# Cross-attention with a block-quantized FFN on 8 cores: turns by DMA, the first bias as a product, block scales on GpSimd

### Which function is being tuned?

```python
def block_quant(v, m_bits, bk):                 # bk = 32, m_bits = 3
    vb = v.reshape(*lead, K // bk, bk)
    amax = jnp.max(jnp.abs(vb), axis=-1, keepdims=True)
    e = jnp.floor(jnp.log2(jnp.maximum(amax, 2.0 ** -126)))
    scale = jnp.exp2(e - m_bits)
    return (jnp.round(vb / scale) * scale).reshape(v.shape)

def lowprec_linear(x, w, b, m_bits, bk):
    return jnp.einsum('bsk,nk->bsn', block_quant(x), block_quant(w)) + b

def attention(q_in, ctx, mask):                 # 77 context rows, E = 512, one head
    q = q_in @ Wq.T + bq;  k = ctx @ Wk.T + bk;  v = ctx @ Wv.T + bv
    a = jnp.where(mask == 0, -jnp.inf, q @ k.T / sqrt(512))
    return softmax(a) @ v @ Wo.T + bo

x = x + attention(layernorm(x), ctx_1024, mask)            # x: (4, 2048, 512)
h = gelu(lowprec_linear(layernorm(x), w_fc, b_fc))         # hidden 2048, exact gelu
out = x + lowprec_linear(h, w_proj, b_proj)
```

### What was edited?

`x`, `hid` 0 to 5 and `wp` 1 to 3 are turned by DMA transposes that SyncE issues after its loads; `wfc`, `wp` 0, `hid` 6 and `hid` 7 stay with TensorE and ScalarE. Both FFN biases are cut into three bf16 parts, laid out as rows, and enter each bank as a product of 3 rows; `bfc`, its 1 MB load, `seed` and `prime` are gone. The block scales are found by four GpSimd operations. The w_in ring has 4 slots, the padding column of `xn` and `hid` is gone, and ScalarE issues the stores. `x` 0 and 1 come ahead of `wp` 0. The bias and column loads go first, WvT goes ahead of w_fc block 2 and WoT ahead of block 3. The filler products of `KEEP_WARM` are gone, and attention of group 0 runs as one piece.

```diff
-W_RING = 3
+W_RING = 4
 STREAM = (
-    ("wfc", 0), ("wfc", 1), ("wfc", 2), ("wfc", 3), ("wp", 0), ("x", 0), ("x", 1), ("wp", 1), ("hid", 0),
-    ("wp", 2), ("x", 2), ("hid", 1), ("wp", 3), ("x", 3), ("hid", 2), ("hid", 3), ("hid", 4),
+    ("wfc", 0), ("wfc", 1), ("wfc", 2), ("wfc", 3), ("x", 0), ("x", 1), ("wp", 0), ("wp", 1), ("hid", 0),
+    ("wp", 2), ("hid", 1), ("x", 2), ("x", 3), ("wp", 3), ("hid", 2), ("hid", 3), ("hid", 4),
     ("hid", 5), ("hid", 6), ("hid", 7),
 )
+PE_TURNED = [job for job in STREAM if job[0] == "wfc" or job in (("wp", 0), ("hid", 6), ("hid", 7))]
+DMA_TURNED = [job for job in STREAM if job not in PE_TURNED]
...
         @block.sync
+            def turn(job):
...
+                sp.wait_ge(q_done, i + 1)
+                if kind == "wp":
+                    for r in range(WIDE // E):
+                        sp.dma_start_transpose(wpT[:, n * KC:(n + 1) * KC, r * P:(r + 1) * P],
+                                               q_val[:, i % 2, r * E:(r + 1) * E]).then_inc(done, 16)
+                elif kind == "x":
+                    sp.dma_start_transpose(xqT[:, 2 * n:2 * n + 2, :, :].rearrange("p t c r -> p (t c) r"),
+                                           q_val[:, i % 2, 0:HALF]).then_inc(done, 16)
+                else:
...
+                    need(sp, proj_done, n - HQT_RING + 1)
+                    sp.dma_start_transpose(hqT[:, n % HQT_RING, :, :], q_val[:, i % 2, :]).then_inc(done, 16)
...
+            for job in DMA_TURNED:
+                turn(job)
         @block.gpsimd
+            def block_scale(job):
...
+                pool.wait_ge(q_max, i + 1)
+                need(pool, q_scale, i)
+                nc.gpsimd.tensor_scalar(q_mid[:, 0:n], upper, float(EXP_STEP), 0.5 - EXP_STEP / 2, ALU.max, ALU.add)\
+                    .then_inc(q_centred, 1)
+                pool.wait_ge(q_centred, i + 1)
+                nc.gpsimd.tensor_scalar(q_exp[:, 0:n], q_mid[:, 0:n], TO_STEPS, -TO_STEPS, ALU.add, ALU.add)\
+                    .then_inc(q_stepped, 1)
...
+                nc.gpsimd.tensor_scalar(inverse, q_exp[:, 0:n], -1.0, float(EXP_TOP), ALU.mult, ALU.add)\
+                    .then_inc(q_inverse, 1)
+                pool.wait_ge(q_inverse, i + 1)
+
+                need(pool, q_done, i - 1)
+                nc.gpsimd.tensor_copy(q_sc[:, i % 2, 0:n, :], spread(q_exp[:, 0:n], 2)).then_inc(q_scale, 1)
         @block.tensor
+            def fc(T):
...
                     for j in range(HALF // E):
                         cols = slice(u * HALF + j * E, u * HALF + (j + 1) * E)
+                        bank = fc_ps[u][:, j * E:(j + 1) * E]
+                        nc.tensor.matmul(bank, unscale_rows[:, :], bias_rows[:, cols], start=True, stop=False)
                         for c in range(KC):
...
             turn(("wfc", 3))
-            attend(0, 2)
-            attend(0, 3)
             scores(1)
-            prime()
+            ready_bank(0, 1)
+            fc(0)
+            fc(1)
+            probs_turned(1)
+            ready_bank(1, 1)
             turn(("wp", 0))
-
-            pe.wait_ge(sc_scaled, GROUPS)
-            warm(KEEP_WARM[0])
...
         @block.vector
             def block_out(job, half=None):
...
-                need(dve, turned, halves_before(i - 1) if i else 0)
+                if i >= 2 and STREAM[i - 2] in PE_TURNED:
+                    dve.wait_ge(turned, halves_through(STREAM[i - 2]))
+                elif i >= 2:
+                    dve.wait_ge(dma_turned[DMA_TURNED.index(STREAM[i - 2]) % 2], turn_count(STREAM[i - 2]))
...
-            for i in range(STEP["x", 2], len(STREAM)):
+            for i in range(STEP["x", 2], len(STREAM) - 1):
                 block_max(STREAM[i])
...
+                block_int(STREAM[i - 1])
+                block_out(STREAM[i - 1])
+            block_max(("hid", 7))
+            for T in (6, 7):
+                for half in range(2):
+                    block_int(("hid", T), half)
+                    block_out(("hid", T), half)
```

More of the change, by code:

```diff
@@ L63, with halves_before, halves_through, turn_count @@
 JOB_BANKS = 4
-AT_ONCE = 4
 LAST = 2
-KEEP_WARM = (18, 6)
 WARM = 24
-def halves_before(i):
-    return sum(HALVES[:i])
+def halves_before(job):
+    return 2 * PE_TURNED.index(job)
+def halves_through(job):
+    return halves_before(job) + 2
+def turn_count(job):
+    k = DMA_TURNED.index(job)
+    return 16 * sum(TURN_PARTS[DMA_TURNED[j]] for j in range(k % 2, k + 1, 2))
 def parts_before(i):
     return i + max(0, i - (len(STREAM) - LAST))
-def halves_through(job):
-    return halves_before(STEP[job] + 1)
 def need(eng, semaphore, count):
@@ L156, in xattn_ffn @@
         w_in = sb("w_in", [P, W_RING, WIDE], F32)
-        xn = [sb(f"xn{i}", [P, HALF // BLK, PAD], F32) for i in range(2)]
-        hid = [sb(f"hid{i}", [P, WIDE // BLK, PAD], F32) for i in range(HID_RING)]
+        xn = [sb(f"xn{i}", [P, HALF // BLK, BLK], F32) for i in range(2)]
+        hid = [sb(f"hid{i}", [P, WIDE // BLK, BLK], F32) for i in range(HID_RING)]
         q_top = sb("q_top", [P, 2, WIDE // BLK], F32)
         q_inv = sb("q_inv", [P, 2, WIDE // BLK], F32)
+        q_mid = sb("q_mid", [P, WIDE // BLK], F32)
+        q_exp = sb("q_exp", [P, WIDE // BLK], F32)
         q_sc = sb("q_sc", [P, 2, WIDE // BLK, 2], I16)
@@ L208, in xattn_ffn @@
         xn_done = sem("xn_done")
[L209 removed]
+        q_max, q_centred, q_stepped, q_inverse, q_scale, q_int, q_done = (
+            sem(n) for n in ("q_max", "q_centred", "q_stepped", "q_inverse", "q_scale", "q_int", "q_done"))
         turned, turned_out = sem("turned"), sem("turned_out")
[L211 removed]
+        dma_turned = [sem(f"dma_turned{i}") for i in range(2)]
+        fc_done, staged = sem("fc_done"), sem("staged")
         proj_seeded, proj_done, proj_out = (sem(n) for n in ("proj_seeded", "proj_done", "proj_out"))
@@ L222, in tile_of, with blocks_of @@
             return T // TILES, T % TILES
+        def blocks_of(job):
+            return (HALF if job[0] == "x" else WIDE) // BLK
         block = ctx.enter_context(nc.Block())
@@ L249, in load_rows, with bias_to_rows @@
                 sp.dma_start(mask_in[g][:, :], mask_g[g]).then_inc(mask_loaded[g], 16)
+            def bias_to_rows(r):
+                for first, n, left in ((0, HC, 0), (HC, KC, HID)):
+                    sp.dma_start(bias_rows[r:r + 1, left:left + n * P].rearrange("o (p c) -> o p c", c=n),
+                                 bias_part[:, r, first:first + n]).then_inc(bias_in, 16)
+            def turn(job):
+                kind, n = job
+                i = STEP[job]
+                done = dma_turned[DMA_TURNED.index(job) % 2]
+                sp.wait_ge(q_done, i + 1)
[7 more added lines that the diff above has]
+                else:
+                    if n == 0:
+                        sp.wait_ge(vals_done, 1)
+                    need(sp, proj_done, n - HQT_RING + 1)
+                    sp.dma_start_transpose(hqT[:, n % HQT_RING, :, :], q_val[:, i % 2, :]).then_inc(done, 16)
+            sp.dma_start(bias_rest[:, 0:HC], b_fc.rearrange("(p c) -> p c", c=HC)).then_inc(rest_in, 16)
+            sp.dma_start(bias_rest[:, HC:BIAS_COLS], b_proj.rearrange("(p c) -> p c", c=KC)).then_inc(rest_in, 16)
+            for a, b in ((bk_col, bk), (bq_col, bq), (bv_col, bv)):
+                sp.dma_start(a[:, :], b).then_inc(rows_in, 16)
             load_weights(0)
@@ L358, in _ @@
             mask_bias(0)
+            block_scale(("wfc", 2))
             scores_masked(0)
             alive(0)
+            block_scale(("wfc", 3))
+            inverse_root2(0)
+            inverse_root2(1)
+            inverse_root1(1)
             mask_bias(1)
-            inverse_root1(1)
-            inverse_root2(0)
+            block_scale(("x", 0))
+            block_scale(("x", 1))
             scores_masked(1)
-            inverse_root2(1)
+            block_scale(("wp", 0))
             alive(1)
+            block_scale(("wp", 1))
+            block_scale(("hid", 0))
+            block_scale(("wp", 2))
             inverse_root2(2)
+            block_scale(("hid", 1))
             inverse_root2(3)
+            for i in range(STEP["x", 2], len(STREAM)):
+                block_scale(STREAM[i])
         @block.scalar
@@ L394, in turn_away @@
                 kind, n = job
-                for h in range(HALVES[STEP[job]]):
-                    k = halves_before(STEP[job]) + h
+                for h in range(2):
+                    k = halves_before(job) + h
                     act.wait_ge(turned, k + 1)
@@ L511, in projected, with store @@
                     proj_seed(T + 2)
+            def store(T):
+                g, t = tile_of(T)
+                act.wait_ge(proj_out, T + 1)
+                nc.scalar.dma_start(out_g[g][:, t, :], x1[g][:, t, :]).then_inc(stored[T % 2], 16)
             act.wait_ge(const_ready, 1)
@@ L558, in _ @@
             proj_seed(1)
-            turn_away(("wp", 1))
-            gelu(2, (0,))
```

(111 more changed lines are left out.)

259 lines of the change are left out of this document (98 added, 161 removed).

### What does the profiler show before the change?

The page is one execution under the profiler, slowest core; times in us unless marked ns, Lnnn a source line. Parts: engine busy times, 40 slices in busy tenths (PEclk is TensorE's granted clock), DMA queues, the critical chain, the costliest instruction groups (busy, mean ns, idle before and its releaser), DMA issues.

```text
span 171.8 us, 2237 instructions; the slowest of 8 cores (163.7 to 171.8 us)
## 1 busy us (share of the span) xinstructions
PE 142.1 (83%) x842; PEld 88.4 (51%) x842; DVE 129.1 (75%) x184; ACT 105.8 (62%) x155; POOL 24.3 (14%) x40
## 2 busy tenths in 40 slices
PE   4929999598999797928578499679996979999991
PEld 1409998598966366313223165243553525555550
DVE  4675999907645974999598082999999999999800
ACT  3014253600184774795964889999996699766451
POOL 3005013601501224600000242000000000000000
PEclk9995579955559999996978969999999999999999
DMA  5989999999980050000000000000000003111112
GB/s 160 230 240 359 259 351 345 350 328 333 320 302 1 2 210 34 4 0 0 0 0 0 0 4 0 0 0 0 0 4 0 2 0 122 65 61 61 61 49 77
DMA packets 7640, 18.61 MB, mean 108 GB/s; under 512 B 1022, under 2 KB 1406, under 8 KB 6862
## 3 DMA queue, kind: packets, MB, share of 16 engines
q1 hardware_dynamic: 7630, 18.47, 32.9%
HBM read 16.37 MB, written 2.10 MB: 107 GB/s over the span
## 4 chain that ended last, share of the span: by engine, by line
PE 52%; ACT 34%; DMA 4%; issue 3%; SPq 3%; POOL 2%; DVE 1%; ACTq 0%
PE fc_ps L630 12%; ACT hid L500 8%; ACT fc_ps L486 8%; PE proj_ps L727 7%; PE attn_ps L727 7%; PE fc_ps L707 6%; PE attn_ps L649 6%; PE turn_ps L605 6%; DMA bv_col<-in_bv 4%; ACT wpT L418 3%; ACT hqT L418 3%; ACT xn L478 3%; PE attn_ps L680 3%; PE proj_ps L638 2%; PE proj_ps L680 2%
## 5 line engine op out<-in xcount | busy, mean ns | idle before, releaser
L707 PE MATMUL fc_ps<-wfcT,xqT 128*128 128x512 bf16 x128 | 32.9, 412 | 3.0 <-ACT xqT L418 1.6
L605 PE MATMUL turn_ps<-identb,q_val 128*128 128x128 bf16 x288 | 22.2, 234 | 5.3 <-ACT wpT L418 4.4
L605 PEld LDWEIGHTS turn_ps<-identb,q_val 128*128 128x128 bf16 x288 | 20.2, 107 | 11.1 <-issue 6.6
L707 PEld LDWEIGHTS fc_ps<-wfcT,xqT 128*128 128x128 bf16 x128 | 12.9, 105 | 21.3 <-issue 5.6
L907 DVE TENSOR_TENSOR q_val<-q_num,q_sc 128x2048 bf16<-128x2048 int16 (+1 forms) x22 | 23.0, 1046 | 0.4
L500 ACT ACTIVATE hid<-fc_ps 128x1024 f32<-128x1024 f32 x16 | 16.2, 1017 | 7.8 <-PE fc_ps L707 7.7
L862 DVE TENSOR_REDUCE q_top<-hid 128x64 f32<-128x2112 f32 x8 | 18.8, 2346 | 2.0 <-ACT hid L500 2.0
L418 ACT ACTIVATE hqT<-turn_ps 128x1024 bf16<-128x1024 bf16 x16 | 15.7, 1018 | 6.0 <-PE turn_ps L605 6.0
L890 DVE SCALAR_TENSOR_TENSOR q_num<-hid,q_inv 128x2048 int16<-128x2048 f32 (+1 forms) x10 | 18.6, 1856 | 0.0
L890 DVE SCALAR_TENSOR_TENSOR q_num<-w_in,q_inv 128x2048 int16<-128x2048 f32 x8 | 18.3, 2282 | 0.0
L486 ACT ACTIVATE fc_ps<-bfc 128x1024 f32<-128x1024 f32 x16 | 16.5, 1028 | 0.4
(11 more groups left out here) (100 smaller groups left out, 196.2 us busy)
## 6 DMA issues: line engine op xcount, KB each, us to landing
w_in<-in_w_proj SPq DMA_DIRECT2D x4, 1024.0 KB, 13.9
w_in<-in_w_fc SPq DMA_DIRECT2D x12, 256.0 KB, 8.1
out<-x SPq DMA_DIRECT2D x8, 256.0 KB, 2.4
hid<-in_WkT SPq DMA_DIRECT2D x1, 1024.0 KB, 8.9
x<-in_WqN SPq DMA_DIRECT2D x1, 1024.0 KB, 9.9
xin<-in_x SPq DMA_DIRECT2D x2, 512.0 KB, 11.8
w_in<-in_w_fc SPq DMA_DIRECT2D x1, 1024.0 KB, 15.7
x<-in_WvT SPq DMA_DIRECT2D x1, 1024.0 KB, 16.9
```

The costliest lines, as they stand in the source:

```text
L605: mm = nc.tensor.transpose(turn_ps[k % 2][:, j * P:(j + 1) * P], q_val[:, i % 2, col:col + P], identb[:, :])
L707: mm = nc.tensor.matmul(fc_ps[u][:, j * E:(j + 1) * E], xqT[:, T, c, :], wfcT[:, c, cols], start=False, stop=(c == KC - 1), skip_group_che ...
```

### What were the times without the change?

| | |
|---|---|
| median of 3 runs | 174.23 us (173.99 to 175.35) |
| profiled execution | 173.95 us, span 171.8 us on the slowest core |
| TensorE busy | 142.1 us (83%) |
| VectorE busy | 129.1 us (75%) |
| ScalarE busy | 105.8 us (62%) |
| GpSimd busy | 24.3 us (14%) |
| DMA | 18.61 MB; rates of 230 to 359 GB/s up to about 50 us |

### What was predicted before the run?

TensorE was taken to set the pace to about 60 us, then ScalarE's chain, then VectorE from 107 us. Terms -4 -5 +1.5 +1.5 +1 = -5, rounded up by a small saving at the start, gave 168.5 us, range 161 to 176.

### Faster or slower?

Change in run time: +4.9%.

The changed kernel took 183.81 us as the median of 4 runs (182.11 to 186.49), the kernel before 174.74 us beside it (173.99 to 175.35). The ratio is 1.0486, with a 95% interval of 1.0288 to 1.0684: slower by 5%, outside the forecast range and on its other side. The profiled execution took 182.87 us.

A forecast was written before the change was run, and what follows sets the result against it.

The forecast's parts named there:

- The sum: Whole kernel: savings of 4 and 5 us against costs of 1.5, 1.5 and 1 us, summed as -5 us.
- What stood behind the last q_val: Kernel end: 9.2 us of last turn, product and store behind VectorE's last q_val, which ended at 162.6 us before.
- The idle time of VectorE from 75 to 107 us: VectorE idles about 10 us there, waiting for GELU, attention and normalize; 4 us expected back.
- The clock: TensorE's clock may be lower where it idles: 1 us allowed as a cost.
- 39 forecast: ScalarE loses 16 seeds and 22 half turns, about 39 us of its 106 us.
- The 5 us that VectorE was to save on its scale operations: Scale operations leaving VectorE: about 7 us over all, 5 us of it where VectorE sets the pace.
- 5 estimated: A DMA turn of 512 KB was estimated to land in 5 us, off the path.
- The rival that the forecast named: DMA turns at a third of a copy's rate; three to four 3 us waits, 178 us; slower by over 1%: 0.16.

### Why was the prediction wrong?

The forecast was 168.5 us, 6 us faster than before. The change made the kernel 9 us slower (183.8 against 174.7 us). The main cause is the bias of the first FFN product (`fc`), which the change brings in as 32 products of three rows on TensorE. With them taken out, the changed kernel took 174.75 us: the whole loss came back. Put alone into the kernel before, in place of ScalarE's seeds, they gave 182.7 us against 175.3. In the mean span of all cores, taking them out gave 8.5 us (175.0 to 166.5) and putting them alone into the kernel before cost 5.1 (167.7 to 172.8).

**The term that was missing.** The sum counted what ScalarE and VectorE lose and had no line for the 32 products that TensorE gains, as if three rows were nearly free. Each takes TensorE 0.32 us, longer than a full product of 128 rows and 512 columns (four in 0.97 us), and 0.54 us where the granted clock is at its low level of 1.2 GHz: 14.6 us busy in all. The Trainium skill says in "TensorE: Matmul & The Clock Gate", section "Why this matters for your kernels", that a single product with 32 rows takes the same time as one with 128; the trace agrees that rows save nothing (0.32 us with 3 rows, 0.24 with 128), and has the short one dearer. Nor was there room for them: in the trace of before, TensorE was already busy 13.7 of 15 us from 120 to 135 us, and 13.9 of 15 from 135 to 150 (columns: TensorE, weight loads, VectorE, ScalarE, GpSimd busy; granted clock; DMA share, GB/s).

```profile
120.00:135.00 15.00, 13.70 (x93) 7.33 (x92) 15.00 (x16) 12.04 (x13) 0.00 (x0) 1.00 0.00 1
135.00:150.00 15.00, 13.92 (x101) 7.49 (x99) 14.90 (x13) 13.68 (x18) 0.00 (x0) 1.00 0.15 54
```

**What stood behind the last q_val.** The forecast took the kernel's end as VectorE's last q_val plus the 9.2 us that had lain behind it. Measured were 15.0 us. From 138.3 us up to the turn of `hid` 6 at 165.8 us TensorE had no idle moment. The step that failed is to move an engine's end without asking whether the engine behind it can follow. The bias products are not what made this backlog: they are about 5 us of TensorE's work in tiles 4 to 7 (16 times 0.32), but without them its last product still came 10.7 us after the last q_val, for 11.3 with them (means of the cores). The traces point to w_proj block 3 instead. TensorE needs it turned before it can go on, and from that moment to its last product it took, on the slowest cores, 38.4 us in the changed kernel, 37.8 without the bias products and 37.5 before the change. VectorE needed 33.3 us from that block's q_val to its last one, where it had needed 38.4, because the new order of jobs does more of its work ahead of the block. What VectorE saves behind that block cannot bring the end forward. This is read from the traces; no run moved the block. Its q_val and the first products that use it, in the kernel before and in the changed one:

```profile
123.05 1.21 DVE L907 TENSOR_TENSOR q_val<-q_num,q_sc 128x2048 bf16<-128x2048 int16 x1
130.76 1.04 PE L727 MATMUL proj_ps<-wpT,hqT 128*128 128x512 bf16 x4 [0.22 <-ACT wpT L418]
```

```profile
130.75 1.23 DVE L929 TENSOR_TENSOR q_val<-q_num,q_sc 128x2048 bf16<-128x2048 int16 x1
138.31 1.04 PE L788 MATMUL proj_ps<-wpT,hqT 128*128 128x512 bf16 x4 [1.59 <-DMA wpT<-q_val]
```

**The idle time of VectorE from 75 to 107 us.** Here 4 us were to come back with ScalarE relieved. Instead the stretch from the first `fc` product to the last product of attention grew by 14.0 us on the slowest core, and VectorE waited for attention as before, only later: 12.3 us in front of the second layer norm's statistics instead of 5.7. Two things are shown in it. The products: without them the stretch was 26.1 us in the mean of the cores, with them 34.0. And the new order, which puts three tiles of `fc` in front of attention's last pair instead of two: with the old order for attention, and ScalarE's `normalize` of x pair 2 ahead of its GELU of tile 2, the stretch was 29.5 us and the kernel took 179.1 us, 4.7 less. How the two add up is open: without the products, the old order in a form without that last exchange gave 176.7 us, 2 us more than the new order.

**The clock.** 1 us was allowed for a lower TensorE clock. Tiles 2 and 3 of the changed kernel ran at 1.2 GHz almost throughout, 9.2 and 9.4 us where tile 4 at 2.4 GHz took 5.15: 8.3 us in two tiles. The expectation was that the clock falls where TensorE idles. It did fall at 91.4 us, within a wait of 2.2 us, but it stayed low while tile 2 ran without an idle moment, and rose only at 105.1 us, when the tile was nearly done. It fell again at 108.5 us, 1.4 us after a wait of 1.6 us had ended, and stayed low through tile 3. Why it did not rise is open: the mean clock of the stretch was 0.73 with the products and 0.82 without, but 0.69 without them in another order, and 0.88 with them in the kernel before. What the clock does is shown; that the products alone lower it is not.

**What held, and what only seemed to.** ScalarE lost 36.7 us (39 forecast). The 5 us that VectorE was to save on its scale operations where it sets the pace seem to be there, as it needed 5.0 us less from the first maximum of x pair 2 to its last q_val. That is luck: about 3.4 us of it are two operations that the new order does ahead of that stretch (2.35 and 1.22 us in the trace of before, overlapping their neighbours a little), and the scale operations had taken only 2.6 us in it. The term was about twice too large. The first scale operation on GpSimd took 0.43 us alone (at 11.4 us) and was held for 2.41 us beside VectorE's rounding with its two inputs, and cost nothing there: VectorE waited 8.0 us in all for scales, all of it before 39 us. The Trainium skill, "GPSIMD Engine Reference", section "Specifications", lists GpSimd's SBUF interfaces as shared with VectorE, with contention beside instructions of two SBUF inputs; the trace agrees. A turn by DMA of 512 KB landed in 3.7 us (5 estimated) and one of 256 KB in 2.7. TensorE waited for turns three times, 2.1 us for the first `x`, 1.3 us for an `hid` and 1.6 us for w_proj block 3, which is turned in four pieces that SyncE issues in 5.12 us: its q_val was there at 132.0 us, the turned block at 138.3. The rival that the forecast named, turns of `x` and `hid` so slow that the kernel takes 178 us, was not what made it slow.

So without the products the rest of the change came out level with the kernel before (174.75 against 174.47 us), 6 us above the forecast. In the traces VectorE's stretch is 8.3 us shorter than before (54.9 for 63.2, a part of it work moved ahead), and what is lost again stands on both sides of it: 4.5 us up to the last product of attention, and 5.0 us behind the last q_val. Seeding by ScalarE in the changed kernel gave 179.3 us, halfway: TensorE lost its 14.6 us of products and waited 6.1 us in front of `fc`.

### What carries over to other kernels?

Before work moves from one engine to another, write a line for each engine in each stretch, the receiving one first; an engine busy 13.8 of 15 us has room for 1.2, whatever engine the chain of waits names. Do not count a matrix product with few rows as cheap: a bias as one three-row product for every four real ones cost a third of those four here. When VectorE or ScalarE is made faster, look at what the next engine still has to do when they are done, and which of its inputs comes last.

### What did the runs show that was not expected?

- A product of 3 rows and 512 columns took 0.32 us in the stream where full ones took 0.24. In the kernel before with these products, one with 97 rows took 0.22 us and one with 3 rows 0.31, in the same stretch and at the same clock. In the changed kernel the second bias has 3 rows as well, and its product takes 0.32 us. Why is open.
- One part of a large change carried its whole loss when it was taken out, 183.8 to 174.8 us, and most of it when it was put in alone, 175.3 to 182.7 us, but not in the same place: in the changed kernel 7.9 of the 9.3 us behind the first `fc` product lay ahead of attention's last product, in the kernel before all of it lay behind (means of the cores).
- Without the products TensorE stood still for 8.5 to 9.1 us on every core until two w_proj blocks were turned by DMA; with them these waits were 0.8 to 4.1 us.
- TensorE stayed at its low clock level for 9.3 us (109.5 to 118.8) with no idle time. In the kernel before, 105 to 120 us ran at a granted clock of 1.00 with 3 us idle.
- ScalarE's `normalize(2)` ahead of `gelu(2)` shortened VectorE's stretch by 4.5 us (61.1 to 56.6, means of the cores) and the time behind the first `fc` product by 3.5 us.
